# Weights of the first key head split ahead of the others, and the key's softmax moved between two normalisations on VectorE

## The chip, the core and the metric

The kernel runs on one core of a Trainium2 chip. The metric is the device time of one execution in microseconds (us); lower is better. TensorE (PE) multiplies, VectorE (DVE), ScalarE (ACT) and GpSimd (POOL) work on tiles of 128 partitions, and SyncE (SP) issues most DMAs. Each engine runs its own instructions in program order and waits on semaphores for the others.

## The reference

One transformer layer over 8 sequences of 512 tokens, 512 wide, in float32: attention with 16 query heads and 4 key heads, then a mixture of 32 experts. The change touches the attention alone. For each key head it adds two results, halved: ordinary causal attention with rotated queries and keys, and a gated linear attention whose queries and keys are softmaxes over the 128 features.

```python
q, k, v = h @ Wq, h @ Wk, h @ Wv              # h = layernorm(x); 16 and 4 heads of 128
qs, ks = softmax(q), softmax(k)               # over the 128 features of a head
gl = log_sigmoid(k) / 16                      # the gate
sq, sk = rotary(q), rotary(k)
S = S * exp(gl_t)[:, None] + ks_t v_t         # per token;  o_gla_t = qs_t S
y = softmax(causal(sq @ sk.T / sqrt(128))) @ v
x = x + concat(0.5 * y + 0.5 * o_gla) @ Wo
x = x + experts(layernorm(x))
```

## The kernel before

**Units and steps.** The attention phase works in units, one for each sequence and key head: 32 units, c = 0 to 31, with g the key head. Unit c attends for its own key head and, in the same pass, *prepares* the next one (projections, rotation, softmaxes, gates). Each unit has four steps, s = 0 to 3. Step s attends query head s, projects token tile s of the next key head, and turns the features of tile s-1 over to PE. Before unit 0 stand the `head` (norm of the first x, split of the weights) and a unit with c = None that only prepares. The last unit prepares nothing, so 31 units with c do both.

**Split weights.** Products run in float16: each float32 weight is scaled and split in a high part (ACT, L386) and the remainder, the low part (DVE, L531). Before, `head` splits six staged pieces of 128x2048 (four of Wq, then Wk, Wv), and PE begins its first product when all six low parts are there (`pe.wait_ge(w_low, STAGES)`). The four pieces of Wo are loaded into freed stages and split one in each step of the c = None unit, by ACT and DVE. x is normalised on POOL (L344) in the head, as it is in later sequences.

**One step on DVE.** The order is written out by hand. `diagonal` (L599) adds the gated part onto the diagonal block of the transposed probabilities; `row_max` (L583), `normalise` (reciprocal L589, multiplication L591) work on the softmax of a query block i = 3, 2, 1, 0 (512, 384, 256 and 128 columns). Near the end of step s, DVE normalises blocks 3 and 2 of the next query head; then `gate_logs` (L619), then `soften_keys`, which takes one reciprocal of all five sums (L625) and multiplies the key's exponentials (L627). In units with g = 2 a part of the next x follows (`x_low`, L565), in units with g = 1 its statistics (L536).

**Who waits for these.** PE's `turn_features` (L874) waits for the softened key, the gate and the rotated features; PE's `turn_probs` (L797) of block i waits for `normalise` of i. On POOL, `rotate` (L296, L297) runs before `soften_queries` (L302), which waits for the reciprocals; then `out_low` (L337); in units with g = 2, `norm` of the next x (L344) follows at the top of the next step; then `differences` (L313, L316). ACT makes the five exponentials (L454), queries first, key last. After each `diagonal`, ACT copies the other blocks (`past`, L418) and takes the next exponential (`exponent`, L412); after the last of them it makes `span` (L469), for which DVE's `turned_low` (L634) waits, and for that PE's `turn_softmax` (L895).

Of the kernel before, what the change touches and what calls it, by code (L numbers as in the profile page):

```python
# [6 lines left out]
P = 128  # L7
# [10 lines left out]
DC = DM // P  # L18
# [23 lines left out]
def attention_phase(nc, x, w_q, w_k, w_v, w_o, consts, x2, acc, rows):  # L42
# [3 lines left out]
    with ExitStack() as ctx:  # L46
# [62 lines left out]

        loaded = sem("constants_loaded")  # L110
        stage_loaded = [sem(f"stage_loaded{n}") for n in range(DC + 2)]
        w_high = sem("w_high")
        w_low = sem("w_low")
# [21 lines left out]
        qk_ready = sem("qk_ready")  # L135
        val_ready = sem("val_ready")
        exps_ready = sem("exps_ready")
        inv_ready = sem("inv_ready")
# [55 lines left out]

        def weight_parts(n):

            if n < DC:
                return stage[n], [w[:, n, :] for w in wq]
            if n < STAGES:
                m = n - DC  # L200
                return (stage[n].rearrange("p (c g d) -> p c g d", g=KV, d=DH), [w[:, :, :, m * DH:(m + 1) * DH] for w in wkv])
            m = n - STAGES
            return wo_stage[m], [w[:, G * m:G * (m + 1), :].rearrange("p h d -> p (h d)") for w in wo]
# [25 lines left out]
        def _(sp):  # L229
            sp.dma_start(x_in[:], x[0].rearrange("(i p) d -> p i d", p=P)).then_inc(x_loaded, 16)  # L230
            sp.dma_start(rope[:], consts["rope"].rearrange("(i p) a d -> p i a d", p=P)).then_inc(loaded, 16)
            for to, name in ((ident, "ident"), (upto, "upto"), (beyond, "beyond"), (keep, "keep")):
                sp.dma_start(to[:], consts[name]).then_inc(loaded, 16)
            for n in range(DC):
                sp.dma_start(stage[n], w_q[n * P:(n + 1) * P, :]).then_inc(stage_loaded[n], 16)
            for n, w in ((DC, w_k), (DC + 1, w_v)):
                sp.dma_start(stage[n].rearrange("p (c n) -> p c n", c=DC), w.rearrange("(c p) n -> p c n", p=P)).then_inc(stage_loaded[n], 16)
            for n in range(DC):
# [39 lines left out]
        def _(pool):  # L278
# [98 lines left out]
        def _(act):  # L377
            act.preload_act_table_set("natural_log_exp_and_others")

            def split_high(n):  # L380
                if n < STAGES:
                    act.wait_ge(stage_loaded[n], 16)
                else:
                    act.wait_ge(stage_loaded[n - STAGES + 1], 32)
                whole, (high, low) = weight_parts(n)
                nc.scalar.activation(high, whole, ACT.Copy, scale=W_SCALE).then_inc(w_high, 1)  # L386
# [89 lines left out]
            def unit(c, b, g, prepare, more):  # L476
# [6 lines left out]
                for s in range(NT):  # L483
# [5 lines left out]
                    if c is not None:  # L489
                        past(c, s, 2)  # L490
                        exponent(c, s, 0)
                    if prepare and s:
                        turned(NT * ua + s - 1, ua, p, s - 1)
# [27 lines left out]
        def _(dve):  # L521
            dve.wait_ge(loaded, ALL_LOADS)
            nc.vector.tensor_copy(ident_b[:], ident[:]).then_inc(masks_cast, 1)


            nc.vector.tensor_scalar(future_b[:], beyond[:], NEG * GATE_NORM, None, ALU.mult).then_inc(masks_cast, 1)

            def split_low(n):
                dve.wait_ge(w_high, n + 1)
                whole, (high, low) = weight_parts(n)  # L530
                nc.vector.scalar_tensor_tensor(out=low, in0=whole, scalar=W_SCALE, in1=high, op0=ALU.mult,  # L531
# [89 lines left out]

            def soften_keys(a):
# [57 lines left out]
            def unit(c, b, g, prepare, more):  # L680
# [9 lines left out]
                for s in range(NT):  # L690
# [35 lines left out]
                    if c is None:  # L726
                        split_low(STAGES + s)
                if prepare:
# [16 lines left out]
        def _(pe):  # L745
# [113 lines left out]
            def value_products(a, ub, i, gn):  # L859
                for d in range(DC):  # L860
                    for m, (x_part, w) in enumerate(THREE):
                        ins = nc.tensor.matmul(qkv_ps[:, G * DH:G * DH + 2 * DH], x_t[x_part][:, d, i * P:(i + 1) * P],
                                               wkv[w][:, d, gn, :], start=(d == 0 and m == 0),
                                               stop=(d == DC - 1 and m == 2))
# [50 lines left out]
            def unit(c, b, g, prepare, more):  # L915
# [4 lines left out]
                if c is None:  # L920
                    pe.wait_ge(w_low, STAGES)
                if c is not None:
# [1083 lines left out]
```

## Time and profile before

| | us |
|---|---|
| median of 3 runs | 2803.81 (2800.75 to 2809.6) |
| the profiled execution: its time | 2808.7 |
| its span, first to last instruction | 2806.3 |
| busy in the span: PE, DVE, ACT, POOL | 2542.8, 1916.5, 1572.8, 1562.9 |

The rows that follow are from that one execution. Busy times of PE are modelled and overlap at the ends of instructions, so a wait of PE can be larger than the idle time that a row shows. Times in a timeline are from the start of the span.

### The profile page before, as it was taken

The numbers are of one execution on the slowest core, as the hardware profiler recorded it, in microseconds if no ns is written. First come the engines' busy times: TensorE is split into PE (matmuls) and PEld (weight loads), VectorE is DVE, ScalarE is ACT, GpSimd is POOL, SyncE is SP. The second block draws the span as 40 slices with busy tenths as digits, with TensorE's granted clock in tenths as the row PEclk, the third lists the DMA queues.
The fourth block names the chain that finished last, engine by engine and source line by source line (L and its number), as shares of the span: only waits on it lengthen the run. The fifth ranks groups of instructions, "written<-read, shape, count | busy, mean of one in ns | idle before, by whom it ended". The sixth has DMA issues, their size and how long they took to land. (4 is left out here: it accounts for less than half of the span.)

```text
span 2806.3 us, 52828 instructions
## 1 busy us (share of the span) xinstructions
PE 2542.8 (91%) x16740; PEld 1731.9 (62%) x16740; DVE 1916.5 (68%) x4603; ACT 1572.8 (56%) x4783; POOL 1562.9 (56%) x2010
## 2 busy tenths in 40 slices
PE   3899999999999999999999999999966899979882
PEld 2566666666666666666666666666644355457661
DVE  5777767777776776777677677777746677647661
ACT  4666556666665565666566566656634243247661
POOL 3556546655655565566556456655511666646563
PEclk9899999999999999999999999999997999989996
DMA  4500000000000000000000000000011213249986
GB/s 172 190 1 16 1 31 1 16 31 1 2 16 31 2 16 31 1 1 16 31 1 16 16 16 2 1 31 2 1 43 68 108 60 136 74 150 262 261 227 150
DMA packets 65359, 156.80 MB, mean 56 GB/s; under 512 B 13368, under 2 KB 14648, under 8 KB 64257
## 3 DMA queue, kind: packets, MB, share of 16 engines
q1 hardware_dynamic: 48624, 132.91, 14.0%
q0 software_dynamic: 16384, 16.33, 3.2%
q10 hardware_dynamic: 80, 4.19, 0.5%
q8 instruction: 141, 2.31, 0.3%
q14 instruction: 130, 1.06, 0.1%
HBM read 120.31 MB, written 81.40 MB: 72 GB/s over the span
## 5 line engine op out<-in xcount | busy, mean ns | idle before, releaser
L284 POOL TENSOR_TENSOR parts<-qk,rope 128x640 f32<-128x640 f32 x128 | 197.0, 1539 | 452.2 <-issue 303.4
L412 ACT ACTIVATE prob<-score_ps,neg_max 128x512 f32<-128x512 f32 (+3 forms) x512 | 271.9, 532 | 249.8 <-DVE neg_max L583 213.5
L808 PE MATMUL out_ps<-prob_t,val 128*128 128x512 f32 (+3 forms) x1024 | 307.3, 444 | 14.3 <-ACT prob_t L418 10.3
L781 PE MATMUL score_ps<-kr_t,qr_t 128*128 128x512 f16 (+3 forms) x1536 | 284.8, 301 | 13.2 <-ACT prob L412 11.4
L591 DVE TENSOR_SCALAR prob<-prob,inv_sum 128x512 f32<-128x512 f32 (+3 forms) x512 | 273.2, 534 | 18.0
L808 PEld LDWEIGHTS out_ps<-prob_t,val 128*128 128x128 f32 x1024 | 186.0, 191 | 134.8 <-issue 63.1
L583 DVE TENSOR_REDUCE neg_max<-score_ps 128x1 f32<-128x512 f32 (+3 forms) x512 | 237.0, 482 | 26.2 <-PE score_ps L783 20.1
L454 ACT ACTIVATE soft<-qk,neg_top 128x128 f32<-128x128 f32 x640 | 247.0, 387 | 0.8
L854 PE MATMUL qkv_ps<-wq_high,x_t_high 128*128 128x512 f16 x512 | 197.2, 385 | 15.8 <-DVE wkv_low L531 15.8
L324 POOL TENSOR_TENSOR k_dec<-decay,keys 128x32 f32<-128x32 f32 (+3 forms) x512 | 165.0, 353 | 83.1 <-ACT decay L474 83.1
L296 POOL TENSOR_TENSOR rot<-parts 128x320 f32<-128x320 f32 x128 | 110.6, 864 | 167.7 <-DVE parts L613 167.7
L589 DVE RECIPROCAL inv_sum<-row_sum 128x1 f32<-128x1 f32 x512 | 81.1, 158 | 174.5 <-ACT prob L412 174.3
L854 PE MATMUL qkv_ps<-wq_low,x_t_high 128*128 128x512 f16 x512 | 196.8, 384 | 0.0
L854 PE MATMUL qkv_ps<-wq_high,x_t_low 128*128 128x512 f16 x512 | 196.2, 383 | 0.0
L337 POOL TENSOR_TENSOR o_t_low<-parts,o_t_high 128x512 f16<-128x512 f32 x128 | 147.9, 1156 | 76.3 <-ACT parts L428 76.3
L781 PEld LDWEIGHTS score_ps<-kr_t,qr_t 128*128 128x128 f16 x1536 | 135.7, 98 | 83.0 <-ACT prob L412 38.5
L302 POOL TENSOR_TENSOR soft<-soft,inv_tot 128x512 f32<-128x512 f32 x128 | 145.9, 1140 | 63.3 <-DVE inv_tot L625 63.3
L437 ACT ACTIVATE qk<-qkv_ps 128x640 f32<-128x640 f32 x128 | 90.0, 703 | 153.2 <-issue 138.3
L1770 POOL DMA_INDIRECT acc<-e_yo,e_goal x64 | 110.6, 1729 | 107.7 <-issue 90.2
L418 ACT COPY prob_t<-prob_ps 128x384 f32<-128x384 f32 (+1 forms) x256 | 94.3, 368 | 117.9 <-DVE prob_t L599 116.3
L1243 POOL DMA_INDIRECT rows<-r_yn,r_sk_i x128 | 129.0, 1008 | 53.9 <-issue 45.5
L313 POOL TENSOR_TENSOR decay<-keys 128x512 f32<-128x512 f32 x128 | 142.4, 1112 | 6.1 <-ACT keys L461 4.2
(281 smaller groups left out, 7807.5 us busy)
## 6 DMA issues: line engine op xcount, KB each, us to landing
held_expert_w<-in_L_ffn_W_gate_dram SPq DMA_DIRECT2D x32, 512.0 KB, 5.2
held_expert_w<-in_L_ffn_W_up_dram SPq DMA_DIRECT2D x32, 512.0 KB, 6.6
held_expert_w<-in_L_ffn_W_down_dram SPq DMA_DIRECT2D x32, 512.0 KB, 7.7
rows<-const_empty_dram SPq DMA_DIRECT2D x1, 10560.0 KB, 39.6
e_xg<-rows SPq DMA_DIRECT2D x32, 330.0 KB, 4.8
x_in<-_attn_hidden_states_dram SPq DMA_DIRECT2D x8, 1024.0 KB, 5.4
x_acc<-_attn_hidden_states_dram SPq DMA_DIRECT2D x8, 1024.0 KB, 5.4
x<-x_acc SPq DMA_DIRECT2D x8, 1024.0 KB, 4.3
```

Of the source, the lines that this page charges most:

```text
L284: nc.gpsimd.tensor_tensor(parts[:, 1, :].rearrange("p (h d) -> p h d", d=HALF), qk[:].rearrange("p (h d) -> p h d", d=HALF), rope[:, i, 1: ...
L302: nc.gpsimd.tensor_tensor(q, q, inv_tot[:, 0:G].unsqueeze(2).to_broadcast([P, G, DH]), ALU.mult).then_inc(soft_query_ready, 1)
L313: nc.gpsimd.tensor_tensor(decay[:, 0:NSUB * P].rearrange("p (c s) -> p c s", s=P), mid.to_broadcast([P, NSUB, P]), run.unsqueeze(1).to_bro ...
L324: ins = nc.gpsimd.tensor_tensor(k_dec[:, s, 0:m], decay[:, s * P:s * P + m], keys[:, 0:m], ALU.mult)
L337: nc.gpsimd.tensor_tensor(o_t[1][:, h, :], o_whole, o_t[0][:, h, :], ALU.subtract).then_inc(o_t_ready, 1)
L412: nc.scalar.activation(prob[:, i % 2, 0:w], score_ps[i % 2][:, 0:w], ACT.Exp, bias=neg_max[:, j:j + 1], accum_out=row_sum[:, j:j + 1]).the ...
L454: ins = nc.scalar.activation(soft[:, h * DH:(h + 1) * DH], qk[:, h * DH:(h + 1) * DH], ACT.Exp, bias=neg_top[:, h:h + 1], accum_out=tot[:, ...
L583: nc.vector.tensor_reduce(neg_max[:, j:j + 1], score_ps[i % 2][:, 0:w], AX_X, ALU.max, negate=True).then_inc(max_ready, 1)
L591: nc.vector.tensor_scalar(prob[:, i % 2, 0:w], prob[:, i % 2, 0:w], inv_sum[:, j:j + 1], None, ALU.mult).then_inc(prob_ready, 1)
L781: nc.tensor.matmul(score_ps[i % 2][:, 0:w], qr_t[p][:, q_, h, i * P:(i + 1) * P], kr_t[p][:, k_, 0:w], start=(n == 0), stop=False)
L808: nc.tensor.matmul(out_ps[:, j * P:SEQ], val[p][:, j, :], prob_t[:, j, j * P:SEQ], start=(j == 0), stop=False, skip_group_check=True)
L854: ins = nc.tensor.matmul(qkv_ps[:, 0:G * DH], x_t[x_part][:, d, i * P:(i + 1) * P], wq[w][:, d, gn * G * DH:(gn + 1) * G * DH], start=(d = ...
```

## The change

The weights of key head 0 (for each piece of Wq its first 512 columns, for Wk and Wv the first 128 columns of each of four chunks) are loaded first, in six loads of their own, and split as six slices in `head`, between the parts of x. PE's first product then waits for these slices alone. The other three key heads' parts are loaded behind them (10 loads) and split in the order of `SPLITS`: three in `head`, then two in each of the steps 0 to 2 of the c = None unit and one in step 3, the pieces of Wo among them. The first x is normalised on DVE instead of POOL, and the cast of the masks stands behind the statistics.

In every prepared step, ACT takes the key's exponential before the queries'. DVE takes the key's reciprocal by itself and the queries' four after it, and the order on DVE becomes: normalise block 3; gate; key's reciprocal; key's multiplication; queries' reciprocals; normalise block 2. Before, both normalisations stood ahead of the gate.

```diff
-        wkv = [sb(f"wkv_{n}", [P, DC, KV, 2 * DH], FP16) for n in ("high", "low")]
+        wkv = [sb(f"wkv_{n}", [P, KV, DC, 2 * DH], FP16) for n in ("high", "low")]
...
+        SPLITS = (5, 0, 1, 2, STAGES, 3, STAGES + 1, 4, STAGES + 2, STAGES + 3)
+        REST_LOADS = [16] * DC + [16 * (KV - 1)] * 2
...
+            for n in range(STAGES):
+                load_part(n, 0, 1, slice_loaded[n])
+            for n in SPLITS:
+                if n < STAGES:
+                    load_part(n, 1, KV, stage_loaded[n])
             for n in range(DC):
-                sp.wait_ge(w_low, min(n + 2, DC + 1))
+                sp.wait_ge(w_low, SPLITS.index(n + 1) + 1)
...
-                for i in range(NT):
-                    norm(0, i)
...
                 root(0)
+                slice_of_high(0)
+                slice_of_high(1)
                 for i in range(NT):
                     turned_x(0, i, tr_ps[i % 2])
-                for n in range(STAGES):
-                    split_high(n)
-                act.wait_ge(w_low, STAGES)
+                    slice_of_high(2 + i)
+                for m in range(3):
+                    split_high(m)
...
-                for h in range(G + 1):
+                for h in (G, *range(G)):
                     ins = nc.scalar.activation(soft[:, h * DH:(h + 1) * DH], qk[:, h * DH:(h + 1) * DH], ACT.Exp,
                                                bias=neg_top[:, h:h + 1], accum_out=tot[:, h:h + 1])
+                    if h == G:
+                        ins.then_inc(key_exp_ready, 1)
                 ins.then_inc(exps_ready, 1)
...
-                        split_high(STAGES + s)
+                        split_high(3 + 2 * s)
+                        if s < NT - 1:
+                            split_high(4 + 2 * s)
...
+            def first_norm(i):
+                dve.wait_ge(newton_step, 8)
+                nc.vector.tensor_scalar(x_in[:, i, :], x_in[:, i, :], mv[:, i, 0:1], rstd[:, i:i + 1],
+                                        ALU.subtract, ALU.mult).then_inc(xn_ready, 1)
...
                 variances(0)
+                masks()
                 refine(0)
                 for i in range(NT):
+                    first_norm(i)
+                slice_of_low(0)
+                slice_of_low(1)
+                for i in range(NT):
                     x_low(0, i, tr_ps[i % 2])
-                for n in range(STAGES):
-                    split_low(n)
+                    slice_of_low(2 + i)
+                for m in range(3):
+                    split_low(m)
...
+            def query_totals(a):
                 dve.wait_ge(exps_ready, a + 1)
                 dve.wait_ge(soft_query_ready, a)
-                nc.vector.reciprocal(inv_tot[:], tot[:]).then_inc(inv_ready, 1)
-                dve.wait_ge(inv_ready, a + 1)
+                nc.vector.reciprocal(inv_tot[:, 0:G], tot[:, 0:G]).then_inc(inv_ready, 1)
+
+            def soften_keys(a):
+                dve.wait_ge(key_exp_ready, a + 1)
+                nc.vector.reciprocal(inv_tot[:, G:G + 1], tot[:, G:G + 1]).then_inc(key_inv_ready, 1)
+                dve.wait_ge(key_inv_ready, a + 1)
...
                         normalise(c, s + 1, 3)
-                        normalise(c, s + 1, 2)
                     if prepare:
                         gate_logs(NT * ua + s)
                         soften_keys(NT * ua + s)
+                        query_totals(NT * ua + s)
+                    if c is not None and s < G - 1:
+                        normalise(c, s + 1, 2)
...
                 if c is None:
-                    pe.wait_ge(w_low, STAGES)
+                    pe.wait_ge(slice_low, STAGES)
```

## Rows read from the trace of the kernel before

**Rows 1.** Windows view: busy PE, PEld, DVE, ACT, POOL; PEclk, DMA share, GB/s.

```profile
300.00:600.00 300.00, 293.81 (x1927) 204.76 (x1925) 217.41 (x547) 186.49 (x636) 179.30 (x237) 1.00 0.04 12
```

**Rows 2.** What PE waited for, 97 to 1905 us: total, times, longest.

```profile
PE tr_ps L874 <- DVE soft L627: 14.8, 70, 0.3
```

**Rows 3.** Timeline of PE in an ordinary step: start, duration, line, operands.

```profile
1133.12 0.30 PE L874 MATMUL tr_ps<-ident,rot 128*128 128x128 f32 x1 [0.18 <-DVE soft L627]
...
1134.25 0.49 PE L797 MATMUL out_ps<-ident,prob 128*128 128x128 f32 x3
...
1137.39 0.60 PE L895 MATMUL tr_ps<-ident,soft 128*128 128x128 f32 x4
```

**Rows 4.** Timeline of DVE in that step.

```profile
1130.93 0.52 DVE L591 TENSOR_SCALAR prob<-prob,inv_sum 128x512 f32<-128x512 f32 x1
1131.37 0.15 DVE L589 RECIPROCAL inv_sum<-row_sum 128x1 f32<-128x1 f32 x1
1131.56 0.83 DVE L591 TENSOR_SCALAR prob<-prob,inv_sum 128x384 f32<-128x384 f32 x1
1132.32 0.28 DVE L619 SCALAR_TENSOR_TENSOR gate<-qk,logs 128x128 f32<-128x128 f32 x1
1132.52 0.18 DVE L625 RECIPROCAL inv_tot<-tot 128x5 f32<-128x5 f32 x1
1132.73 0.29 DVE L627 TENSOR_TENSOR soft<-soft,inv_tot 128x128 f32<-128x128 f32 x1
1132.93 0.28 DVE L599 TENSOR_TENSOR prob_t<-prob_ps,local 128x128 f32<-128x128 f32 x1
...
1134.43 0.76 DVE L591 TENSOR_SCALAR prob<-prob,inv_sum 128x256 f32<-128x256 f32 x1
...
1136.58 0.28 DVE L634 SCALAR_TENSOR_TENSOR kr_t<-tr_ps,kr_t 128x128 f16<-128x128 f32 x1
```

**Rows 5.** Timeline of POOL in that step.

```profile
1131.12 1.05 POOL L297 TENSOR_TENSOR rot<-parts 128x320 f32<-128x320 f32 x1
1132.77 1.15 POOL L302 TENSOR_TENSOR soft<-soft,inv_tot 128x512 f32<-128x512 f32 x1 [0.60 <-DVE inv_tot L625]
1133.88 1.16 POOL L337 TENSOR_TENSOR o_t_low<-parts,o_t_high 128x512 f16<-128x512 f32 x1
```

**Rows 6.** Timeline of a unit's last step, where no normalisation precedes the gate.

```profile
1156.33 0.87 POOL L297 TENSOR_TENSOR rot<-parts 128x320 f32<-128x320 f32 x1
1156.38 0.96 DVE L619 SCALAR_TENSOR_TENSOR gate<-qk,logs 128x128 f32<-128x128 f32 x1
```

**Rows 7.** Timelines of POOL, DVE and PE in a step with g = 2.

```profile
1006.51 2.22 POOL L344 TENSOR_SCALAR x_in<-x_in,mv,rstd 128x512 f32<-128x512 f32 x1
1006.51 0.35 DVE L591 TENSOR_SCALAR prob<-prob,inv_sum 128x256 f32<-128x256 f32 x1
...
1008.89 0.66 PE L895 MATMUL tr_ps<-ident,soft 128*128 128x128 f32 x4
```

**Rows 8.** Timelines of DVE and PE in a step with g = 1.

```profile
1196.66 0.35 DVE L591 TENSOR_SCALAR prob<-prob,inv_sum 128x256 f32<-128x256 f32 x1
...
1198.41 0.28 DVE L634 SCALAR_TENSOR_TENSOR kr_t<-tr_ps,kr_t 128x128 f16<-128x128 f32 x1
...
1199.03 0.60 PE L895 MATMUL tr_ps<-ident,soft 128*128 128x128 f32 x4
```

**Rows 9.** DMA view of the first microsecond: KB, us from issue to landing.

```profile
x_in<-_attn_hidden_states_dram SPq DMA_DIRECT2D x1, 1024.0 KB, 5.8
```

**Rows 10.** Timeline of the head.

```profile
8.56 2.46 DVE L536 BATCH_NORM_STATS2 bn<-x_in 128x6 f32<-128x512 f32 x4
...
13.97 8.25 POOL L344 TENSOR_SCALAR x_in<-x_in,mv,rstd 128x512 f32<-128x512 f32 x4
...
24.12 0.69 DVE L565 SCALAR_TENSOR_TENSOR x_t_low<-tr_ps,x_t_high 128x512 f16<-128x512 f32 x1 [1.36 <-ACT x_t_high L397]
...
39.28 0.61 PE L854 MATMUL qkv_ps<-wq_high,x_t_high 128*128 128x512 f16 x1 [15.82 <-DVE wkv_low L531]
```

More of the change, by code:

```diff
@@ L110, in attention_phase @@
         loaded = sem("constants_loaded")
+        slice_loaded = [sem(f"slice_loaded{n}") for n in range(DC + 2)]
         stage_loaded = [sem(f"stage_loaded{n}") for n in range(DC + 2)]
+        slice_high = sem("slice_high")
+        slice_low = sem("slice_low")
         w_high = sem("w_high")
@@ L136, in attention_phase @@
         val_ready = sem("val_ready")
+        key_exp_ready = sem("key_exp_ready")
+        key_inv_ready = sem("key_inv_ready")
         exps_ready = sem("exps_ready")
@@ L193, in attention_phase, with weight_parts @@
         STAGES = len(stage)
-        def weight_parts(n):
+        SPLITS = (5, 0, 1, 2, STAGES, 3, STAGES + 1, 4, STAGES + 2, STAGES + 3)
+        REST_LOADS = [16] * DC + [16 * (KV - 1)] * 2
+        def weight_parts(n, lo, hi):
             if n < DC:
-                return stage[n], [w[:, n, :] for w in wq]
+                cols = slice(lo * G * DH, hi * G * DH)
+                return stage[n][:, cols], [w[:, n, cols] for w in wq]
             if n < STAGES:
                 m = n - DC
-                return (stage[n].rearrange("p (c g d) -> p c g d", g=KV, d=DH), [w[:, :, :, m * DH:(m + 1) * DH] for w in wkv])
+                return (stage[n].rearrange("p (g c d) -> p g c d", g=KV, d=DH)[:, lo:hi, :, :].rearrange("p g c d -> p (g c) d"),
+                        [w[:, lo:hi, :, m * DH:(m + 1) * DH].rearrange("p g c d -> p (g c) d") for w in wkv])
             m = n - STAGES
@@ L233, in _, with load_part @@
                 sp.dma_start(to[:], consts[name]).then_inc(loaded, 16)
-            for n in range(DC):
[L235 to L238, printed above, removed]
-                sp.wait_ge(w_low, min(n + 2, DC + 1))
+            def load_part(n, lo, hi, landed):
+                if n < DC:
+                    cols = slice(lo * G * DH, hi * G * DH)
+                    sp.dma_start(stage[n][:, cols], w_q[n * P:(n + 1) * P, cols]).then_inc(landed, 16)
+                else:
+                    w = (w_k, w_v)[n - DC]
+                    for g in range(lo, hi):
+                        sp.dma_start(stage[n].rearrange("p (g c d) -> p g c d", g=KV, d=DH)[:, g, :, :],
+                                     w.rearrange("(c p) n -> p c n", p=P)[:, :, g * DH:(g + 1) * DH]).then_inc(landed, 16)
+            for n in range(STAGES):
[3 more added lines that the diff above has]
+                    load_part(n, 1, KV, stage_loaded[n])
+            for n in range(DC):
+                sp.wait_ge(w_low, SPLITS.index(n + 1) + 1)
                 sp.dma_start(wo_stage[n].rearrange("p (h n) -> p h n", h=G),
@@ L378, in _, with slice_of_high, split_high @@
             act.preload_act_table_set("natural_log_exp_and_others")
-            def split_high(n):
+            def slice_of_high(n):
+                act.wait_ge(slice_loaded[n], 16)
+                whole, (high, low) = weight_parts(n, 0, 1)
+                nc.scalar.activation(high, whole, ACT.Copy, scale=W_SCALE).then_inc(slice_high, 1)
+            def split_high(m):
+                n = SPLITS[m]
                 if n < STAGES:
-                    act.wait_ge(stage_loaded[n], 16)
+                    act.wait_ge(stage_loaded[n], REST_LOADS[n])
                 else:
-                    act.wait_ge(stage_loaded[n - STAGES + 1], 32)
-                whole, (high, low) = weight_parts(n)
+                    act.wait_ge(stage_loaded[n - STAGES + 1], REST_LOADS[n - STAGES + 1] + 16)
+                whole, (high, low) = weight_parts(n, 1, KV)
                 nc.scalar.activation(high, whole, ACT.Copy, scale=W_SCALE).then_inc(w_high, 1)
@@ L491, in unit @@
                         exponent(c, s, 0)
+                    if c is None and s == 1:
+                        act.wait_ge(w_low, 1)
                     if prepare and s:
@@ L521, in _, with masks, slice_of_low, split_low @@
         def _(dve):
[L522 to L530, printed above, removed]
+            def masks():
+                dve.wait_ge(loaded, ALL_LOADS)
+                nc.vector.tensor_copy(ident_b[:], ident[:]).then_inc(masks_cast, 1)
+                nc.vector.tensor_scalar(future_b[:], beyond[:], NEG * GATE_NORM, None, ALU.mult).then_inc(masks_cast, 1)
+            def slice_of_low(n):
+                dve.wait_ge(slice_high, n + 1)
+                whole, (high, low) = weight_parts(n, 0, 1)
+                nc.vector.scalar_tensor_tensor(out=low, in0=whole, scalar=W_SCALE, in1=high, op0=ALU.mult,
+                                               op1=ALU.subtract).then_inc(slice_low, 1)
+            def first_norm(i):
+                dve.wait_ge(newton_step, 8)
+                nc.vector.tensor_scalar(x_in[:, i, :], x_in[:, i, :], mv[:, i, 0:1], rstd[:, i:i + 1],
+                                        ALU.subtract, ALU.mult).then_inc(xn_ready, 1)
+            def split_low(m):
+                dve.wait_ge(w_high, m + 1)
+                whole, (high, low) = weight_parts(SPLITS[m], 1, KV)
                 nc.vector.scalar_tensor_tensor(out=low, in0=whole, scalar=W_SCALE, in1=high, op0=ALU.mult,
@@ L726, in unit @@
                     if c is None:
-                        split_low(STAGES + s)
+                        split_low(3 + 2 * s)
+                        if s < NT - 1:
+                            split_low(4 + 2 * s)
                 if prepare:
@@ L862, in value_products @@
                         ins = nc.tensor.matmul(qkv_ps[:, G * DH:G * DH + 2 * DH], x_t[x_part][:, d, i * P:(i + 1) * P],
-                                               wkv[w][:, d, gn, :], start=(d == 0 and m == 0),
+                                               wkv[w][:, gn, d, :], start=(d == 0 and m == 0),
                                                stop=(d == DC - 1 and m == 2))
```

1 line of the change is left out of this document (removed).

## The prediction, made before the changed kernel ran

> **What bounds the kernel now.** I read the windows view first. In 300 us of the attention phase PE is busy for 293.8, DVE for 217, ACT and POOL for less [rows 1]: the phase is set by PE's order, and other engines count only where PE waits for them. Next the list of PE's waits: the largest is `turn_features` behind the softened key, 70 times, 14.8 us in all [rows 2]. That is the wait at which the second part of the change aims. Then the timelines of one ordinary step, engine by engine. The reader is to see that PE starts `turn_features` at 1133.12, 0.10 after the key's multiplication ends at 1133.02 [rows 3, 4], and that DVE has run without a pause up to there. So the end of DVE's run sets PE's time in this step. Last the head: PE's first product starts at 39.28 after 15.82 us idle, released by the last low part of the weights [rows 10].
>
> The timelines show one more thing. POOL's L297 runs from 1131.12 to 1132.17, and the normalisation of 384 columns, issued at 1131.56, takes 0.83 and ends 0.22 after L297 [rows 4, 5], while 512 columns took 0.52. The normalisation of 256 columns at 1134.43 takes 0.76 beside L337 and 0.35 in another step [rows 4, 5, 7]. A gate issued 0.05 after L297 takes 0.96 in place of 0.28 and ends 0.14 after it [rows 4, 6]. So a normalisation, or a DVE operation with two operands in SBUF, is held until the POOL instruction under way has ended. `diagonal`, which reads PSUM, is not: 0.28 beside L302 [rows 4, 5].
>
> **The head.** The statistics can start when x has landed, 5.8 after its issue in the first microsecond, so between 5.8 and 6.8, say 6.5, in place of 8.56 [rows 9, 10], since the masks no longer stand ahead of them. From their start to the normalised rstd it took 13.97 - 8.56 = 5.4 [rows 10]; so 11.9. Four normalisations of 128x512 on DVE at 0.44 (issue to issue, nearest row the softmax's 512 columns [rows 4]) give 13.7; POOL's four took 8.25 [rows 10]. DVE then has ten remainders of 128x512 (six slices, four parts of x) at 0.69 at most [rows 10], some 0.6 from issue to issue: 6.0 to 6.9. PE starts at about 20, a gain of 19. The six slices are issued directly behind the constants. What may be given back: the steps 0 to 2 of the c = None unit now hold two splits each. They stand behind the key chain and finish, by my estimate, just before PE comes to `turn_softmax`, under the products; without that cover up to 1 us a step, and slow small loads could cost another. I take -19, bounds -15 and -20. The ten loads more are on SP, which then only waits for the splits.
>
> **The steps: how many.** 31 units prepare, and in each the steps s = 0 to 2 have the moved normalisation: 93 steps. Of these 21 (g = 1, seven units) have statistics behind the key, 21 (g = 2) part of the next x, 51 neither. Step 3 has no normalisation, and its queries, softened 0.4 later, are needed only after the projections. The key's exponential first costs ACT nothing, the extra reciprocal costs DVE 0.2.
>
> **An ordinary step, in the new order.** The block of 512 ends as before, and the gate is issued where the next reciprocal was, at 1131.37. L297 is under way, so the gate ends at 1132.17 + 0.14 = 1132.31 [rows 4 to 6]. The key's reciprocal starts at 1132.24, its multiplication 0.21 later at 1132.45 (POOL is idle), ending at 1132.74 [rows 4]: 0.28 earlier than before. PE's features gain 0.28.
>
> The queries' reciprocal follows at 1132.65. L302 started 0.25 after the reciprocal's start [rows 4, 5], so at 1132.90, and lasts to 1134.05. The second normalisation's reciprocal is issued about 0.10 after the queries' (a short instruction's end less the overlap of 0.08 that rows 4 show), its multiplication 0.19 later: 1132.94, behind L302 by 0.04. A gate that came 0.05 behind was held; a normalisation that tied with L344 was not, 0.35 [rows 6, 7]. 0.04 is nearer to the first, so I take it as held: it ends at 1134.05 + 0.22 = 1134.27, in place of 1132.39.
>
> What is late next: PE's `turn_probs` of block 2 would come at 1134.25 - 0.28 = 1133.97 and waits until 1134.37, 0.12 later than before [rows 3]. On DVE `diagonal` moves from 1132.93 to 1134.19, by 1.26, and with it ACT's copy, the next exponential and the normalisation of block 1. That one was held by L337, 0.76 in place of 0.35, and is free now, so 0.41 comes back: everything after it is 0.85 late, up to L634, which ends at 1136.86 + 0.85 = 1137.71. PE comes to `turn_softmax` at 1134.37 + 3.14 = 1137.51 and waits until 1137.76; it was 1137.39 [rows 3, 4]. The step loses 0.37, x 51 = 19.
>
> **A step with g = 1.** The same 1.26 on `diagonal`, but nothing to give back: block 1 was not held there, 0.35 [rows 8]. L634 ended at 1198.69, PE came at 1199.03 [rows 8]; so 1198.69 + 1.26 + 0.05 = 1200.00, a loss of 0.97, x 21 = 20.
>
> **A step with g = 2.** Before, the normalisation of block 1 tied with L344 at 1006.51 and went first [rows 7]. 1.26 later it finds L344 (some 0.35 later itself, behind L302 and `out_low`) under way until about 1009.1, and ends near 1009.2 in place of 1006.86: 2.37 late. Before, block 0 was held by L344 for about 0.4, which falls away. Left are 1.8 to 2.1 at PE's `turn_softmax` (1008.89); 1.9 x 21 = 40.
>
> **The sum**: -19 + 19 + 20 + 40 = +60 on the profiled execution's 2808.7, so 2868.7. That execution was 4.9 above the median of the runs, so I forecast 2864 for a median.
>
> What a rule would make of it: the Trainium skill (SBUF - State Buffer, "Who interferes with whom") says that `tensor_scalar` and operations with two SBUF inputs share a port pair with GpSimd as an exclusive lock, that whichever is issued first holds it for its whole instruction, and that issue order decides. By that rule L302, issued 0.04 ahead, holds the normalisation back in every step, and the sum is the +60 above; by the tie of rows 7 it is the -15 of the first rival. The held gate of rows 6 agrees with the rule, at 0.96 against 0.28.
>
> **The rivals.**
>
> *DVE goes first at the second normalisation (faster).* It decides at a lead of L302 somewhere between 0 and 0.05. Then the normalisation takes 0.42, `diagonal` is 0.35 late, PE gets block 2 in time, and L634 loses nothing: -0.1 x 51; g = 1 +0.1 x 21; g = 2 about +0.4 x 21, as L344 moves along with the normalisation. +5 with the head's -19: 2790. For it: the tie. Against it: rows 6.
>
> *As meant: nothing is held.* The gate gets in ahead of L297, being issued just as the block of 512 ends, and the second normalisation ahead of L302. PE's recorded idle of 0.18 a step goes, 93 x 0.18 = 17 or more: 2804 - 19 - 17 = 2768. For it: in the trace POOL too is delayed by DVE (L297 1.05 in rows 5, 0.87 in rows 6). Against it: two races must be won.
>
> *The gate gets in ahead of L297, but L302 still goes ahead of the second normalisation.* The key is held behind L297 instead and all is 0.2 to 0.3 earlier: 51 x 0.1 + 21 x 0.7 + 21 x 1.7 = 56, with -19 +37: 2841. The bound within my case.
>
> *The delays find slack that I don't see*, and the head's gain is eaten by the steps or stands alone: 2785 to 2805. Against it: slack at `turn_softmax` is 0.53 in the ordinary step and 0.34 with g = 1 [rows 3, 4, 8].
>
> **How the numbers follow.** Chances: the forecast 0.49, the gate ahead but L302 first 0.16, DVE first 0.18, as meant 0.09, slack 0.08. The first two are slower: 0.65. DVE first, as meant and 0.03 of the slack are faster: 0.30; 0.05 is within 0.3% (8.4 us, about what a measurement can tell). The likeliest case by itself spans 2845 to 2885 (0.2 a step either way). The range for 8 in 10 has to take in DVE first: 2782 to 2885, leaving out mainly "as meant".
>
> **What the profile would show.** Right: PE's first product near 20; in ordinary steps gates of 0.96, the normalisation of 384 columns near 1.3, ending after L302; PE waiting at `turn_softmax` for `turned_low`, most in units with g = 2; the wait of `turn_features` for the key nearly gone. Wrong: normalisations of 0.42 beside L302, or gates of 0.28 with L297 stretched; or delays of this size with PE still busy all through. The forecast stands or falls with a lead of some 0.04 us.

## The result, and the profile after

The changed kernel takes 2841.72 us (median of 4 runs, 2840.74 to 2843.44), the kernel before 2804.26 (4 runs beside them): a ratio of 1.0129, interval 1.0117 to 1.0141. It is slower by 37 us. The forecast was 2864, in a range of 2782 to 2885. The profiled execution took 2843.44, with a span of 2841.4; before, the span was 2806.3.

Lines have moved: the multiplication of `normalise` is L643 (L591 before), the gate L671, the key's reciprocal and multiplication L681 and L683, the queries' reciprocals L677, `diagonal` L651, `turned_low` L690, `x_low` L611; on POOL `rotate` L318 and L319, `soften_queries` L324, `out_low` L359, `norm` L366, `differences` L335; on PE `turn_features` L934, `turn_queries` L948, `turn_probs` L857, `turn_softmax` L955, the first product L914.

**The head** of the kernel after, timelines of DVE and PE:

```profile
6.68 2.48 DVE L582 BATCH_NORM_STATS2 bn<-x_in 128x6 f32<-128x512 f32 x4 [6.68 <-DMA x_in<-_attn_hidden_states_dram]
...
11.88 1.92 DVE L571 TENSOR_SCALAR x_in<-x_in,mv,rstd 128x512 f32<-128x512 f32 x4
...
19.24 0.68 DVE L566 SCALAR_TENSOR_TENSOR wkv_low<-qr_t,wkv_high 128x512 f16<-128x512 f32 x1
...
19.98 0.61 PE L914 MATMUL qkv_ps<-wq_high,x_t_high 128*128 128x512 f16 x1 [2.01 <-DVE wkv_low L566]
...
94.18 0.30 PE L934 MATMUL tr_ps<-ident,rot 128*128 128x128 f32 x1
```

The first product starts at 19.98 in place of 39.28 [rows 10], and the first `turn_features` of unit 0 at 94.18 in place of 114.14: 20.0 us are gained there.

**PE by stretch and by wait.** The window of 300 to 600 us of after, with the columns of rows 1, and then the three largest of its waits from 97 to 1940 us:

```profile
300.00:600.00 300.00, 289.05 (x1862) 196.48 (x1861) 224.29 (x547) 179.00 (x607) 170.90 (x226) 1.00 0.04 13
```

```profile
PE tr_ps L948 <- DVE x_t_low L611: 15.1, 14, 1.1
PE tr_ps L955 <- DVE kr_t L690: 14.8, 23, 0.7
PE tr_ps L934 <- DVE x_t_low L611: 10.7, 7, 1.5
```

PE is busy for 289 us in place of 294 [rows 1], DVE for more. The wait that the change aims at, `turn_features` for the softened key [rows 2], is gone from the list. The three that lead it now are all behind DVE; only the third stood there before, with 2.8 us in 7 times. The 14.8 us of `turn_softmax` for `turned_low` (L955) come from units with g = 1: 21 of the 23 waits are there, two in ordinary steps and none with g = 2.

**An ordinary step** of after, timelines of DVE, POOL and PE (compare rows 3 to 5):

```profile
895.66 0.53 DVE L643 TENSOR_SCALAR prob<-prob,inv_sum 128x512 f32<-128x512 f32 x1
896.11 0.95 DVE L671 SCALAR_TENSOR_TENSOR gate<-qk,logs 128x128 f32<-128x128 f32 x1
896.98 0.15 DVE L681 RECIPROCAL inv_tot<-tot 128x1 f32<-128x1 f32 x1
897.16 0.29 DVE L683 TENSOR_TENSOR soft<-soft,inv_tot 128x128 f32<-128x128 f32 x1
897.37 0.17 DVE L677 RECIPROCAL inv_tot<-tot 128x4 f32<-128x4 f32 x1
897.46 0.13 DVE L641 RECIPROCAL inv_sum<-row_sum 128x1 f32<-128x1 f32 x1
897.63 1.25 DVE L643 TENSOR_SCALAR prob<-prob,inv_sum 128x384 f32<-128x384 f32 x1
898.80 0.28 DVE L651 TENSOR_TENSOR prob_t<-prob_ps,local 128x128 f32<-128x128 f32 x1
...
900.29 0.35 DVE L643 TENSOR_SCALAR prob<-prob,inv_sum 128x256 f32<-128x256 f32 x1
...
895.86 1.05 POOL L319 TENSOR_TENSOR rot<-parts 128x320 f32<-128x320 f32 x1
897.62 1.04 POOL L324 TENSOR_TENSOR soft<-soft,inv_tot 128x512 f32<-128x512 f32 x1 [0.71 <-DVE inv_tot L677]
...
897.56 0.30 PE L934 MATMUL tr_ps<-ident,rot 128*128 128x128 f32 x1
...
898.93 0.55 PE L857 MATMUL out_ps<-ident,prob 128*128 128x128 f32 x3
...
902.38 0.66 PE L955 MATMUL tr_ps<-ident,soft 128*128 128x128 f32 x4
```

The gate is held until 0.15 after L319. The normalisation of 384 columns is issued 0.01 after POOL's softening, takes 1.25 and ends at 898.88, 0.22 after the softening has (898.66). The block of 256 columns, 0.76 before, is free at 0.35. PE's L857 starts behind the held block, 1.37 after L934 in place of 1.13, and L955 3.45 after that in place of 3.14.

**A step with g = 2** of after, timelines of DVE, POOL and PE (compare rows 7):

```profile
1027.14 1.25 DVE L643 TENSOR_SCALAR prob<-prob,inv_sum 128x384 f32<-128x384 f32 x1
1028.32 0.68 DVE L611 SCALAR_TENSOR_TENSOR x_t_low<-tr_ps,x_t_high 128x512 f16<-128x512 f32 x1
...
1030.40 0.35 DVE L643 TENSOR_SCALAR prob<-prob,inv_sum 128x256 f32<-128x256 f32 x1
...
1029.39 2.07 POOL L366 TENSOR_SCALAR x_in<-x_in,mv,rstd 128x512 f32<-128x512 f32 x1
...
1029.05 0.66 PE L948 MATMUL tr_ps<-ident,rot 128*128 128x128 f32 x4 [1.09 <-DVE x_t_low L611]
```

Here PE's loss is at another place than I had put it: `turn_queries` waits for `x_low`, which stands behind the held block. The block of 256 columns, issued 1.01 after POOL's `norm` began, is not held at all.

PE's time from one `turn_features` to the next, cut at its `turn_probs` of block 2 and at `turn_softmax` (medians over the steps of a kind, worked out from PE's timelines; "forecast" is what the prediction's steps give):

| token tiles, kind of unit | before | after | change | forecast |
|---|---|---|---|---|
| ordinary, first and second | 1.13 + 3.14 + 8.77 | 1.38 + 3.45 + 8.54 | +0.25 +0.31 -0.23 | +0.40 +0.25 -0.28 |
| g = 1, first and second | 1.13 + 3.14 + 8.77 | 1.38 + 4.04 + 8.54 | +0.25 +0.90 -0.23 | +0.97 in all |
| g = 2, second | 1.13 + 3.14 + 9.35 | 2.42 + 3.28 + 8.58 | +1.29 +0.14 -0.77 | +1.9 in all |
| g = 2, third | 1.13 + 3.14 + 8.43 | 2.42 + 3.28 + 8.46 | +1.29 +0.14 +0.03 | +1.9 in all |

With the third and the last tile, where the -0.23 falls into the step behind, the moved steps lose 0.32 each in ordinary units, 0.91 with g = 1 and, with the 1.4 that the change costs ahead of the first tile (`turn_features` waits there for `x_low`, the 10.7 us in 7 times above), 1.0 with g = 2: 51 x 0.32 + 21 x 0.91 + 21 x 1.0 = 56. From the first `turn_features` of unit 0 to the last one the trace has 1978.7 in place of 1922.1, +56.6. Less the head's 20.0, and 1.5 by which the part behind the last one is shorter, that is the +35.1 of the spans.

### The profile page after: what moved, and what is told of

Same layout as the page of the kernel before. It is cut to its first block and busy times, and to the rows that moved or that the text cites. A ratio compares the mean times of both kernels' runs of the same rounds, so it can differ in the third digit from the quotient of the medians.

```text
span 2841.4 us, 52976 instructions
## 1 busy us (share of the span) xinstructions
PE 2565.2 (90%) x16740; PEld 1724.4 (61%) x16740; DVE 2014.0 (71%) x4741; ACT 1573.1 (55%) x4789; POOL 1563.6 (55%) x2005
## 5 line engine op out<-in xcount | busy, mean ns | idle before, releaser
L643 DVE TENSOR_SCALAR prob<-prob,inv_sum 128x512 f32<-128x512 f32 (+3 forms) x512 | 289.8, 566 | 18.1
L318 POOL TENSOR_TENSOR rot<-parts 128x320 f32<-128x320 f32 x128 | 110.7, 865 | 167.4 <-DVE parts L665 167.4
L914 PE MATMUL qkv_ps<-wq_high,x_t_high 128*128 128x512 f16 x512 | 196.7, 384 | 2.0 <-DVE wkv_low L566 2.0
L359 POOL TENSOR_TENSOR o_t_low<-parts,o_t_high 128x512 f16<-128x512 f32 x128 | 158.7, 1240 | 68.8 <-ACT parts L456 68.8
L914 PE MATMUL qkv_ps<-wq_low,x_t_high 128*128 128x512 f16 x512 | 196.3, 383 | 0.0
L914 PE MATMUL qkv_ps<-wq_high,x_t_low 128*128 128x512 f16 x512 | 195.8, 382 | 0.0
L324 POOL TENSOR_TENSOR soft<-soft,inv_tot 128x512 f32<-128x512 f32 x128 | 136.3, 1065 | 89.8 <-DVE inv_tot L677 89.8
L335 POOL TENSOR_TENSOR decay<-keys 128x512 f32<-128x512 f32 x128 | 148.5, 1160 | 50.4 <-ACT keys L491 50.4
```

The lines of the kernel that those rows point to most:

```text
L324: nc.gpsimd.tensor_tensor(q, q, inv_tot[:, 0:G].unsqueeze(2).to_broadcast([P, G, DH]), ALU.mult).then_inc(soft_query_ready, 1)
L335: nc.gpsimd.tensor_tensor(decay[:, 0:NSUB * P].rearrange("p (c s) -> p c s", s=P), mid.to_broadcast([P, NSUB, P]), run.unsqueeze(1).to_bro ...
L359: nc.gpsimd.tensor_tensor(o_t[1][:, h, :], o_whole, o_t[0][:, h, :], ALU.subtract).then_inc(o_t_ready, 1)
L643: nc.vector.tensor_scalar(prob[:, i % 2, 0:w], prob[:, i % 2, 0:w], inv_sum[:, j:j + 1], None, ALU.mult).then_inc(prob_ready, 1)
L914: ins = nc.tensor.matmul(qkv_ps[:, 0:G * DH], x_t[x_part][:, d, i * P:(i + 1) * P], wq[w][:, d, gn * G * DH:(gn + 1) * G * DH], start=(d = ...
```

## The experiments

In the table, each kernel's median, that of the kernel before on the same chip, their ratio with its interval, and from its trace, for the first two tiles of ordinary units: PE's period, and the median time of the normalisations of 384, 256 and 128 columns, which take 0.42, 0.35 and 0.29 when nothing holds them.

| kernel | us | before | ratio | period | 384 | 256 | 128 |
|---|---|---|---|---|---|---|---|
| before | | | 1 | 13.04 | 0.83 | 0.76 | 0.29 |
| after | 2841.72 | 2804.26 | 1.0129 (1.0117 to 1.0141) | 13.37 | 1.25 | 0.35 | 0.29 |
| e1_head_only | 2789.56 | 2806.50 | 0.9945 (0.9928 to 0.9961) | as before | | | |
| e2_steps_only | 2864.60 | 2806.50 | 1.0208 (1.0191 to 1.0225) | as after | | | |
| e3_pool_waits | 2809.63 | 2806.50 | 1.0012 (1.0002 to 1.0022) | 13.21 | 0.42 | 1.03 | 0.29 |
| e4_norm_before_totals | 2805.60 | 2806.50 | 0.9992 (0.9983 to 1.0002) | 13.17 | 0.42 | 0.99 | 0.29 |
| e5_old_places | 2787.90 | 2810.35 | 0.9922 (0.9901 to 0.9943) | 13.02 | 0.83 | 0.99 | 0.29 |
| e6_short_softening | 2777.87 | 2810.35 | 0.9882 (0.9861 to 0.9903) | 12.75 | 0.42 | 0.35 | 0.29 |
| e7_norm_behind_max | 2847.64 | 2810.35 | 1.0133 (1.0112 to 1.0155) | 13.31 | 0.42 | 0.97 | 0.91 |
| e8_totals_late | 2818.55 | 2806.42 | 1.0046 (1.0033 to 1.0060) | 13.28 | 0.42 | 0.35 | 1.03 |
| e9_totals_late_all | 2851.25 | 2806.42 | 1.0156 (1.0142 to 1.0170) | 13.28 | 0.42 | 0.35 | 1.03 |
| e10_x_low_first | 2843.55 | 2808.48 | 1.0128 (1.0107 to 1.0148) | 13.36 | as after | | |
| e11_four_pieces | 2813.28 | 2808.48 | 1.0018 (1.0009 to 1.0028) | 13.19 | 0.61 | 0.82 | 0.29 |
| e12_old_four_pieces | 2804.16 | 2808.48 | 0.9982 (0.9972 to 0.9993) | 13.02 | 0.83 | 0.35 | 0.88 |

**The two parts apart.** The first kernel has the new head and the steps of before (its edit, against the changed kernel, is shown), the second the old head and the new steps:

```diff
-                for h in (G, *range(G)):
+                for h in range(G + 1):
...
                         normalise(c, s + 1, 3)
+                        normalise(c, s + 1, 2)
                     if prepare:
                         gate_logs(NT * ua + s)
                         soften_keys(NT * ua + s)
-                        query_totals(NT * ua + s)
```

> The new head, with the steps in the order of before. Both theories: the head gives about 20 us and the steps cost nothing, so 2784 +- 4. If the smaller loads or the double splits harm something later, nearer to 2800.

> The head of before, with the new order in the steps. If the two parts add up: 2804 + 57 = 2861 +- 5. A sum that misses the changed kernel's 2842 + 20 would show that the parts act on each other.

Measured: 17 us less and 58 us more than before; e1's 2789.56 is 1.6 above the expected range, e2's 2864.60 inside it. By the medians the two make +41 beside the whole change's +37. By the spans, 2785.5 and 2861.2 against 2806.3, it is -20.8 and +54.9, in sum +34.1 against the +35.1 of the whole change: within this scatter the parts add up, and all of the loss is in the steps.

**POOL made to wait, and the normalisation ahead of the reciprocals.** Two ways to let DVE be first at the second normalisation. In e3 POOL's softening waits for it:

```diff
-            def soften_queries(a):
+            def soften_queries(a, after):
                 pool.wait_ge(inv_ready, a + 1)
+                if after:
+                    pool.wait_ge(prob_ready, after)
```

In e4 the order on DVE lets POOL start later:

```diff
-                        query_totals(NT * ua + s)
                     if c is not None and s < G - 1:
                         normalise(c, s + 1, 2)
+                    if prepare:
+                        query_totals(NT * ua + s)
```

> The changed kernel, in which POOL's softening of the queries also waits for the second normalisation, so that the normalisation finds POOL idle. Theory of the hold: the normalisation takes 0.42 in place of 1.25, and an added wait makes the kernel faster: 2800 to 2812 (some of it comes back, because the next normalisation then meets POOL's later instructions). Rival, that the normalisation is late because of what DVE does and waits for ahead of it: nothing gained, 2842 or more.

> The changed kernel with the second normalisation ahead of the queries' reciprocals, so that it is issued before POOL's softening can start. Theory of the hold: 2800 to 2812, as with the added wait, the normalisation at 0.42. Rival: only the 0.1 to 0.2 us of one reciprocal a step, 93 steps, so 2823 to 2833.

Both came out as the theory had it. The block of 384 columns takes 0.42, and the time is that of the kernel before: 1.2 to 1.4% come back. Timelines of DVE and POOL in e3 show what is left:

```profile
872.03 0.42 DVE L645 TENSOR_SCALAR prob<-prob,inv_sum 128x384 f32<-128x384 f32 x1
873.86 1.04 DVE L645 TENSOR_SCALAR prob<-prob,inv_sum 128x256 f32<-128x256 f32 x1
...
872.59 1.04 POOL L326 TENSOR_TENSOR soft<-soft,inv_tot 128x512 f32<-128x512 f32 x1 [1.28 <-DVE prob L645]
873.59 1.16 POOL L361 TENSOR_TENSOR o_t_low<-parts,o_t_high 128x512 f16<-128x512 f32 x1
```

The next block, 256 columns, now falls 0.27 behind the start of `out_low` and is held to 0.15 after its end. That leaves 13.21 a step, where it was 13.04. With what the steps with g = 2 lose besides (14.08 in place of 13.62 in the second tile), it adds up to 19.7 us from the first `turn_features` of unit 0 to the last one, and eats the head's gain.

**The normalisation back in its old place**, ahead of the gate, with all else of the change kept (the key's exponential first, the two reciprocals):

```diff
                         normalise(c, s + 1, 3)
+                        normalise(c, s + 1, 2)
...
-                    if c is not None and s < G - 1:
-                        normalise(c, s + 1, 2)
```

> The changed kernel with both normalisations ahead of the gate again, as before, but with the key's exponential first and the reciprocals apart. Theory of the hold: nothing is held that was not held before, so as the head alone, 2785 to 2795. Rival, that the order of the exponentials or the second reciprocal is what costs: 2810 or more.

Measured 0.9922, the fastest of the kernels that compute everything, with e1 at 0.9945 close to it: 17 to 22 us faster than before. So the one move costs what the change loses; the exponential and the split reciprocals cost nothing that shows. The intervals of e5 and e1 overlap, so which of the two is faster stays open.

**No long softening.** This kernel leaves out most of the queries' softmax: POOL scales one column of each query head. It bounds what the moved key could bring if that instruction held nobody.

```diff
-                nc.gpsimd.tensor_tensor(q, q, inv_tot[:, 0:G].unsqueeze(2).to_broadcast([P, G, DH]),
+                q = q[:, :, 0:1]
+                nc.gpsimd.tensor_tensor(q, q, inv_tot[:, 0:G].unsqueeze(2),
```

> The changed kernel, in which POOL's softening multiplies one column of each of the four queries in place of 128 (the queries' softmax is left out but for these columns). Theory of the hold: the normalisation is no longer held, nor is the one behind it by POOL's later instructions, and what the change was meant to give shows: 2755 to 2775. Rival: as the changed kernel, 2842, less at most 10.

2777.87 is 3 us above what was expected. With the block of 384 columns free the ordinary step of the first two tiles takes 12.75, 0.29 less than before, although the gate is still held (0.95). All of the 0.29 stands ahead of `turn_features` (1.13 + 3.14 + 8.48): so much the key's earlier multiplication is worth where no block is late. With g = 1 the step doesn't gain (13.13 for 13.04).

**Three tries at a better order** of the same work. In e7 the next `diagonal` and `row_max` go ahead of the second normalisation and the reciprocals behind it; in e8 the queries' reciprocals wait until after the block of 256 columns and POOL does `out_low` before the softening, in units with g other than 2; in e9 this holds for all units.

The central lines of e7 and of e8 (the other moves of each are left out here):

```diff
+                    if c is not None and s < G - 1:
+                        diagonal(c, s + 1, 3, g % 2)
+                        row_max(c, s + 1, 1)
+                        normalise(c, s + 1, 2)
+                        if prepare:
+                            query_totals(NT * ua + s)
```

```diff
                         normalise(c, s, 1)
+                        if prepare and s and not (more and g == KV - 2):
+                            query_totals(NT * ua + s - 1)
                         diagonal(c, s, 2, g % 2)
```

> The new head and the key's part ahead, but the second normalisation and the queries' reciprocals moved further back, behind the next query head's first diagonal and maximum, into DVE's wait for ACT. Theory of the hold: diagonals are no longer late, the normalisation finds POOL idle, the key stays 0.28 ahead: 2765 to 2790, the spread being units with g = 2, where POOL's chain ends later. Rival: any order with the key ahead of the second normalisation loses, 2800 or more.

> The new head. In units with g = 0, 1 and 3: block 512, gate, key, block 384 with no reciprocal of the queries between, and the queries' reciprocals behind the next block 256; POOL takes out_low first and softens the queries after it, so that blocks 384 and 256 find POOL idle or nearly so. In units with g = 2 the order of before, with the key's exponential first. Theory of the hold: the features start 0.28 earlier in 72 steps and nothing behind them is late, 2804 - 20 - 20 = 2764, 2755 to 2772. Rival, that POOL's later chain holds another block or the decays come late: 2785 or more.

> As the run before, with the new order in the units with g = 2 too. There the norm of the next x stands between the softening and the differences on POOL, which come some 1.2 us later. Theory of the hold: block 128 meets the end of the norm or of the softening and the decays come late, so 21 steps lose 0.3 to 1.3 against the order of before: 2770 to 2795. If a norm under way holds nothing: as the run before, 2764, or 6 less.

All three missed: 37, 12 and 45 us slower than before. In ordinary units and those with g = 1, the block of 384 columns is free in each, and a later one is held. A step of e7, DVE and POOL:

```profile
886.30 0.42 DVE L643 TENSOR_SCALAR prob<-prob,inv_sum 128x384 f32<-128x384 f32 x1
887.10 0.98 DVE L643 TENSOR_SCALAR prob<-prob,inv_sum 128x256 f32<-128x256 f32 x1
...
889.27 0.91 DVE L643 TENSOR_SCALAR prob<-prob,inv_sum 128x128 f32<-128x128 f32 x1
...
886.89 1.04 POOL L324 TENSOR_TENSOR soft<-soft,inv_tot 128x512 f32<-128x512 f32 x1 [1.93 <-DVE inv_tot L677]
...
889.06 1.04 POOL L335 TENSOR_TENSOR decay<-keys 128x512 f32<-128x512 f32 x1
```

And one of e8, DVE, POOL and PE:

```profile
890.57 0.35 DVE L647 TENSOR_SCALAR prob<-prob,inv_sum 128x256 f32<-128x256 f32 x1
...
892.19 1.03 DVE L647 TENSOR_SCALAR prob<-prob,inv_sum 128x128 f32<-128x128 f32 x1
...
891.09 1.04 POOL L324 TENSOR_TENSOR soft<-soft,inv_tot 128x512 f32<-128x512 f32 x1 [0.71 <-DVE inv_tot L681]
892.09 1.05 POOL L335 TENSOR_TENSOR decay<-keys 128x512 f32<-128x512 f32 x1
...
893.48 0.66 PE L965 MATMUL tr_ps<-ident,soft 128*128 128x128 f32 x4 [0.31 <-DVE kr_t L694]
```

The softening that comes later pushes `differences` against the block of 128 columns, and `turned_low` behind it makes PE wait. In e9 POOL's work is late as a whole in units with g = 2; PE's waits there:

```profile
PE tr_ps L965 <- DVE kr_t L694: 32.6, 66, 0.9
PE tr_ps L973 <- issue: 23.6, 21, 1.4
```

L973 multiplies the values with `k_rest`, which POOL makes behind `norm` and `differences`; in all 21 waits it starts 0.10 after the end of `k_rest`. These 23.6 us are the larger part of what sets e9 apart from e8 (32.7 us).

**The step with g = 2**: `x_low` ahead of the second normalisation.

```diff
+                    if more and g == KV - 2:
+                        x_low(b + 1, s, tr_ps[min(s, 1)])
                     if c is not None and s < G - 1:
                         normalise(c, s + 1, 2)
-                    if more and g == KV - 2:
-                        x_low(b + 1, s, tr_ps[min(s, 1)])
```

> The changed kernel, with x_low ahead of the second normalisation in the 21 moved steps with g = 2. There PE's turn_queries waited 1.09 us for x_low, which stood behind the held normalisation. Theory (a step with g = 2 loses because what is queued behind the held multiplication is late, x_low among it, and not because of the norm on POOL): x_low ends 1.3 us earlier, the wait of turn_queries is gone, and the normalisation still ends 0.21 after POOL's softening, now taking some 0.65; all behind it comes 0.6 earlier: 21 x 0.6 = 13, so 2825 to 2833 beside 2841.7 of the changed kernel. Rival (the hold itself sets these steps, x_low costs nothing): the same time, 2838 to 2845.

The time was the rival's, 1.0128, but not for the rival's reason. A step of it, DVE, POOL and PE:

```profile
1026.06 0.66 DVE L611 SCALAR_TENSOR_TENSOR x_t_low<-tr_ps,x_t_high 128x512 f16<-128x512 f32 x1
...
1026.82 0.65 DVE L643 TENSOR_SCALAR prob<-prob,inv_sum 128x384 f32<-128x384 f32 x1
...
1028.88 0.50 DVE L643 TENSOR_SCALAR prob<-prob,inv_sum 128x256 f32<-128x256 f32 x1
...
1030.58 1.06 DVE L643 TENSOR_SCALAR prob<-prob,inv_sum 128x128 f32<-128x128 f32 x1
...
1028.48 2.07 POOL L366 TENSOR_SCALAR x_in<-x_in,mv,rstd 128x512 f32<-128x512 f32 x1
1030.52 1.04 POOL L335 TENSOR_TENSOR decay<-keys 128x512 f32<-128x512 f32 x1
...
1031.90 0.66 PE L955 MATMUL tr_ps<-ident,soft 128*128 128x128 f32 x4 [1.01 <-DVE kr_t L690]
```

As the theory had it, the wait of `turn_queries` goes, the 384 columns take 0.65 and all behind them is 0.6 earlier. But then the block of 128 columns meets `differences`, 0.06 behind its start, and the same time is lost at `turn_softmax`: in the second tile PE's first two parts are 1.33 and 4.37, with 2.42 and 3.28 in the changed kernel. The 1.1 us moved from one to the other.

**The softening in four pieces**, in the changed kernel (e11) and in that of the old places (e12):

```diff
-                nc.gpsimd.tensor_tensor(q, q, inv_tot[:, 0:G].unsqueeze(2).to_broadcast([P, G, DH]),
-                                        ALU.mult).then_inc(soft_query_ready, 1)
+                for h in range(G):
+                    q = soft[:, h * DH:(h + 1) * DH]
+                    ins = nc.gpsimd.tensor_tensor(q, q, inv_tot[:, h:h + 1].to_broadcast([P, DH]), ALU.mult)
+                ins.then_inc(soft_query_ready, 1)
```

> The changed kernel, with POOL's softening of the queries as four instructions of 128 columns in place of one of 512 (128 columns on POOL take 0.40 to 0.46 in rows of the changed kernel). Theory (a multiplication on DVE is held to the end of the one POOL instruction under way): the normalisation of 384 columns takes 0.6 to 0.7 in place of 1.25, most of the steps' loss comes back, part of it is lost again where the block of 256 columns meets out_low, which is 0.6 later: 2800 to 2825. Rival (DVE stays out until POOL's four are through): 1.7 to 2.0 for the 384 columns, 2850 to 2870.

> The new head, both normalisations ahead of the gate again (the kernel of the old places), and POOL's softening in four instructions of 128 columns. Without the pieces the block of 256 columns was held by out_low, 0.99 in place of 0.35, in a step of 13.03. With them out_low starts 0.4 to 0.6 later, behind the issue of that block. Theory: it takes 0.35 to 0.6, and the time is 2775 to 2788, the fastest so far. Rival (the delay of POOL moves the hold to the next block or makes the decays late): 2788 to 2800.

e11 is as expected. DVE and POOL in one of its steps:

```profile
873.81 0.61 DVE L644 TENSOR_SCALAR prob<-prob,inv_sum 128x384 f32<-128x384 f32 x1
...
873.80 1.59 POOL L325 TENSOR_TENSOR soft<-soft,inv_tot 128x128 f32<-128x128 f32 x4 [0.71 <-DVE inv_tot L678]
```

The block gets in behind the first of the four: 0.61 in place of 1.25, with POOL's four taking 1.59 in all. The hold ends with the one instruction under way. e12 missed, even the rival's range: the block of 256 columns is free, but POOL, 0.4 us later, holds the block of 128 columns for 0.88, and with g = 1 and 2 that of 256 for 0.83.

## Why the prediction was right, and where it was not

**The sign and the mechanism** were right: POOL's softening goes first, and the second normalisation waits for its end, in all 93 moved steps. The bet was on a lead of 0.04 us; the trace shows 0.01 in 90 of them (0.04 in two, 0.20 in one). The prediction decided by which of its two rows was nearer, the gate held at 0.05 or the tie with `norm`; 0.01 is nearer to the tie, so by that reasoning the sign was in part luck. The tie was no guide, for `norm` is another instruction (last section). Beside POOL's `tensor_tensor` the earlier start decides, to within 0.01 us: over the kernels, 70 gates that started from 0.02 ahead of a `rotate` instruction to level with it took 0.28, the 336 that started 0.03 to 0.05 behind one were held, and so were the 252 normalisations of 384 columns that started 0.01 or less behind a whole softening (after, e2, e10). Under 0.005 both outcomes occur. The rival in which DVE goes first was mis-sized: e4 shows it at 0.9992, which is 2802 on 2804.26, and I had written 2790. I had not seen that the block of 256 columns of an ordinary step is then held by `out_low`, and takes 0.99. (Where the prediction speaks of -15 for this rival, its own terms give -14.) The rule of the Trainium skill that I weighed (SBUF - State Buffer, "Who interferes with whom"), that issue order decides, agrees with these 93, and e3 and e4 turn the order and with it the outcome.

**"A gain of 19"** in the head: 20.0 in the trace, with the statistics at 6.68 (6.5 forecast), the normalisation at 11.88 (11.9) and PE at 19.98 (20). e1 alone shows -17 by the medians, -20.8 by the spans.

**"The gate ends at 1132.17 + 0.14"**: 0.15 after L319. The order of starts behind it came as written: counted from the start of the block of 512 columns, the key's reciprocal at 1.32 (1.31 forecast), the queries' at 1.71 (1.72), POOL's softening at 1.96 (1.97).

**"A loss of 0.37"** in an ordinary step: 0.32. I had given the softening its 1.15 of rows 5; in the changed kernel, where the key's multiplication no longer starts just ahead of it, it took 1.04, so `diagonal` is 1.14 late and not 1.26. The 0.41 that the block of 256 columns was to give back came back. With g = 1 it is 0.91 for 0.97.

**The step that failed** is the one with g = 2: "it finds L344 (some 0.35 later itself, behind L302 and `out_low`) under way until about 1009.1, and ends near 1009.2", and with it the term 1.9 x 21 = 40, which measured 1.0 x 21 = 21. This is 19 of the 22 us by which the forecast of 2864 was too high, and it puts the time below the 2845 to 2885 of the forecast's own case. I had taken `norm` for an instruction that holds DVE from its start to its end. Issued 1.0 us into it, the block of 256 columns took 0.35, in all 21 cases. What these steps lose, they lose where I hadn't looked: `x_low` stood in the row of DVE behind the held block, and PE's `turn_queries` waited for it. `turn_softmax`, where the prediction wanted the largest waits in these units, has no wait of over 0.15 us there; those of the profile stand in the units with g = 1. e10 shows that the loss doesn't go away when `x_low` is put right: the next hold takes it.

**The rival at 2841** (the gate ahead of L297, the softening first) came nearest in time, but its mechanism didn't happen: all 93 gates were held. "As meant" was priced at 2768; e6, with the softening's work taken away, stands at 0.9882, which on 2804.26 is 2771; but its gates are still held, so this is near the rival's time without its mechanism.

**What stays open**: why `norm` holds DVE in part of its time only. And a full order of the step in which no block is held was not found; e5 is the best, and in it two blocks of the ordinary step still take 0.83 and 0.99.

## What to carry to other kernels

Before you move a DVE instruction, write POOL's timeline beside DVE's and look for what each of DVE's multiplications will start next to, not only the moved one: here a small shift of POOL or DVE (0.4 us of POOL in e12) moved the hold to another block in eight of the orders that were tried (e3, e4, e7 to e12). A hold costs what stands behind it in DVE's order until PE next waits, so the same hold can cost 0.3 or 1.0 us a step. A long instruction of POOL beside such a chain can be cut: the hold then ends with a piece. But the pieces take longer together (1.59 for 1.04 in e11), and this too has to be laid against the chain: it won 1.1% in e11, and e12 stands at 0.9982 where e5, the same without the pieces, stands at 0.9922.

## What the runs showed of the hardware

**A POOL instruction need not hold DVE through all of its time.** Over the kernels, normalisations issued while `norm` (POOL, `tensor_scalar`, 128x512, 2.07 to 2.35 us) was under way fall into four kinds. Issued at most 0.08 after its recorded start they are not held: before, 256 columns, at 0.01 or less, 21 cases, 0.35 to 0.40; e9, 128 columns, at 0.07 or 0.08, 19 cases, 0.29, with `norm` at 2.14 or 2.15. Issued 0.19 to 0.53 after its start they end 1.16 to 1.23 before its end (e7, 128 columns, 21 cases, 0.36 longer than free; e10, 256 columns, 21 cases, 0.15 longer). Issued later than 0.6 after its start, and more than some 0.75 before its end, they are not held (after, 256 columns, 21 cases, 0.35). Issued less than 0.7 before its end they wait for it: before, 128 columns, 21 cases, ending 0.08 after it; after, 384 columns, 7 cases, ending 0.21 after it. The Trainium skill (SBUF - State Buffer, "Who interferes with whom") says that the side that is first keeps the port pair for the whole instruction; for POOL's `tensor_tensor` of 512 columns these traces agree, for its `tensor_scalar` they don't, and the measurement decides. One of the 19 cases of e9, DVE and POOL:

```profile
1034.94 0.29 DVE L647 TENSOR_SCALAR prob<-prob,inv_sum 128x128 f32<-128x128 f32 x1
...
1034.87 2.14 POOL L366 TENSOR_SCALAR x_in<-x_in,mv,rstd 128x512 f32<-128x512 f32 x1
```

**The end of a held normalisation** stands by its width: 0.08 after POOL's end for 128 columns, 0.15 for 256, 0.21 for 384.
